# Two PSUM pairs that change roles in a selective scan, and side stages placed at other turns

## The chip, the cores and the metric

One core of a Trainium2 chip. The metric is device time in microseconds; the time before is the median of 3 runs, 2164.49 us (2160.51 to 2169.69).

## The reference, cut to what matters

The input x is 128 images of 64 x 64 positions x 4 features. A mean over a linear layer gives 64 tokens of 64 channels for each image, with a class token in front (L = 65). Then a Mamba block with a spectral feed-forward, and a mixture of 8 experts, of which 2 are taken. The part around the change is the selective scan, for 128 channels d and 48 states n:

```python
dA = einsum('bld,dn->bldn', delta, A)
dB_u = einsum('bld,bld,bln->bldn', delta, u, Bm)
dA_cumsum = exp(cumsum(dA, reversed in l, without its own step))
xs = cumsum(dB_u * dA_cumsum, axis=1) / (dA_cumsum + 1e-12)
y = einsum('bldn,bln->bld', xs, Cm) + u * D
```

Around it: two layer norms, a projection to xm and res, a convolution of 4 taps with silu, softplus for delta, a gate silu(res), the output projection; then norm, fc1 with relu, a real DFT over the tokens, a complex product with Wr and Wi, the inverse DFT, fc2; then norm, router, top 2 of 8 experts, gelu experts, and the sum.

## The kernel before, in words

The 128 images are worked in 8 blocks of 16 (NBLK). Each block has a **main part** and side stages. The main part, `iteration(i, ip, pre, post)` on every engine, runs over 48 states n; the partitions hold 16 values of the state index by 8 channels, so one of these 48 steps treats 128 (n, d) pairs for 16 images x 64 positions. Three successive steps (NG = 3) share a group g of 8 channels: du, delta and the sum of delta are the same for them, B and C differ.

For step n: DVE multiplies du by B (L1052, "product", psDU to psX) and runs the scan with a (L1061), to xs. ACT makes a (an exponential, L807) and m (a tanh, L816). POOL multiplies x by C to wz (L563) and m by wz (L570). PE adds up wz and m to psY with two sets of matmuls, add_w and add_z. xs and wz have 2 buffers, m has 3. Six of the 48 steps (BOTH = 7, 15, 23, 31, 39, 47) are done by DVE alone: the scan stays in psX, and L1071 and L1074 take the place of POOL's two.

At the start of each group PE **pulls** du: two matmuls (each recorded as two) spread the rows of 8 channels of du over 128 partitions, to the two banks of psDU. It waits for dBu_done of the step before, so for the third product of the group before; DVE waits for du_set ahead of the first product. PSUM has 8 banks: psDU 2, psX 2, psY 2, side 2.

```python
if n % NG == 0:
    g = n // NG
    at_least(pe, "dBu_done", N)
    for c in range(2):
        last = pulled(psDU[:, c, :], g, ...)
    last.then_inc(s["du_set"], 1)
side_work_at(3 * n, work, i, ip, pre, post)
if n >= 3 or post:
    add_z(i, n - 3)
side_work_at(3 * n + 1, work, i, ip, pre, post)
...
if n >= 2 or post:
    add_w(i, n - 2)
side_work_at(3 * n + 2, work, i, ip, pre, post)
```

The **side stages** of the next block (PRE: turn and h_out make the tokens, ln0 and ln2 the norms, res the gate, cv the convolution, v softplus, bc the B and C, dsum the reversed sum of delta) and of the block before (EARLY: yg, the tail of the class token, proj, x1, hx; LATE: ln3, spectral stages f, dft, mix, fc2, idft, hA, ln4, logits, hid, route, gelu, comb, pick, gate, acc, fin, out_turn, out_out) run between the steps. Each has a turn from 0 to 143 in three lists at the top of the file: turn 3n + k is the k-th of three places in step n, on each engine that has a part of that name. Every queue is strictly in order, so a stage that waits holds back what stands behind it on its engine. All side stages use the same two banks (side), one after the other. The first block's PRE and the last block's EARLY and LATE run alone.

The iterations 0 and 7 stand outside of a hardware loop of three rounds (Fori) whose body holds two iterations; so there is a jump back after the second and the fourth block of the loop ("back edge"), and the other boundaries between its blocks are straight code. SP's queue sends the DMAs: du of the next block at group 6, the sum of delta behind it, B and C from group 7 on, delta and its sum two groups ahead.

## Time and profile before

| What | Value |
|---|---|
| median of 3 runs | 2164.49 us |
| profiled execution | 2165.42 us |
| its span | 2163.6 us |
| mean granted TensorE clock | 0.705 of full speed |
| busy: PE, DVE, ACT, POOL | 69%, 78%, 64%, 77% |
| DMA, mean | 89 GB/s |

The span is what the engines' records cover; busy shares are of the span. A row of a group of instructions ends with the idle time of its engine just ahead of it and what ended that time; a row of the timeline gives the same in square brackets.

### The profile page before, as it was taken

The numbers are of one execution on the slowest core, as the hardware profiler recorded it, in microseconds if no ns is written. First come the engines' busy times: TensorE is split into PE (matmuls) and PEld (weight loads), VectorE is DVE, ScalarE is ACT, GpSimd is POOL, SyncE is SP. The second block draws the span as 40 slices with busy tenths as digits, with TensorE's granted clock in tenths as the row PEclk, the third lists the DMA queues.
The fourth block names the chain that finished last, engine by engine and source line by source line (L and its number), as shares of the span: only waits on it lengthen the run. The fifth ranks groups of instructions, "written<-read, shape, count | busy, mean of one in ns | idle before, by whom it ended". The sixth has DMA issues, their size and how long they took to land.

```text
span 2163.6 us, 32537 instructions
## 1 busy us (share of the span) xinstructions
PE 1502.8 (69%) x11694; PEld 703.8 (33%) x11694; DVE 1684.7 (78%) x1339; ACT 1390.5 (64%) x1809; POOL 1675.1 (77%) x789
## 2 busy tenths in 40 slices
PE   5375667576877767586776767767776866677775
PEld 3141124242433324242242423423242422133253
DVE  2578997889888887788878797778978889888802
ACT  3476557777486665777667774767657776567623
POOL 0489988969888787887889687886989878987810
PEclk8585558776787667776687766866687766566666
DMA  1724532434324432444424343343334343322200
GB/s 70 183 71 118 136 99 61 107 90 106 98 66 117 112 94 58 112 98 101 104 60 107 90 103 82 80 117 90 90 84 116 96 104 85 74 66 68 51 6 6
DMA packets 66846, 193.32 MB, mean 89 GB/s; under 512 B 14448, under 2 KB 22640, under 8 KB 66416
## 3 DMA queue, kind: packets, MB, share of 16 engines
q1 hardware_dynamic: 66672, 191.09, 35.8%
q8 instruction: 98, 1.61, 0.3%
q14 instruction: 76, 0.62, 0.1%
HBM read 172.96 MB, written 13.84 MB: 86 GB/s over the span
## 4 chain that ended last, share of the span: by engine, by line
PE 36%; DVE 19%; POOL 17%; issue 13%; ACT 12%; DMA 1%; POOLq 0%; DVEq 0%; SPq 0%; ACTq 0%
PE ps L1087 36%; POOL wz L563 9%; DVE xs L1061 8%; POOL m L570 5%; DVE ps L1052 4%; ACT a L807 2%; ACT m L816 2%; DVE ps L1061 1%; ACT ln L617 1%; POOL room L372 1%; DVE ps L1071 1%; DVE m L1074 1%; POOL room L377 1%; DVE room L939 1%; POOL room L381 1%
## 5 line engine op out<-in xcount | busy, mean ns | idle before, releaser
L563 POOL TENSOR_TENSOR wz<-xs,Ct 128x1024 f32<-128x1024 f32 x336 | 745.9, 2220 | 250.1 <-DVE xs L1061 170.7
L1061 DVE TENSOR_TENSOR_SCAN xs<-a,ps 128x1024 f32<-128x1024 f32 x336 | 768.0, 2286 | 126.1 <-ACT a L807 65.9
L570 POOL TENSOR_TENSOR m<-m,wz 128x1024 f32<-128x1024 f32 x336 | 792.5, 2359 | 43.4 <-ACT m L816 13.0
L816 ACT ACTIVATE m<-dsum_t,eps_col,Ahalf 128x1024 f32<-128x1024 f32 x384 | 474.5, 1236 | 316.2 <-PE ps L1087 309.1
L1052 DVE TENSOR_TENSOR ps<-ps,Bt 128x1024 f32<-128x1024 f32 x384 | 472.7, 1231 | 58.5 <-PE ps L1087 40.5
L807 ACT ACTIVATE a<-delta_t,Aneg 128x1008 f32<-128x1008 f32 x384 | 431.0, 1122 | 10.3 <-DMA delta_t<-delta_scratch 10.2
L1087 PE MATMUL ps<-m,pack 128*32 128x256 f32 x3072 | 324.4, 516 | 63.3 <-POOL m L570 61.1
L1087 PE MATMUL ps<-wz,pack 128*32 128x256 f32 x2688 | 298.5, 528 | 79.5 <-POOL wz L563 79.4
L1087 PE MATMUL ps<-du,pack 32*128 32x512 f32 x512 | 207.9, 899 | 168.1 <-DVE ps L1052 138.1
L1087 PE MATMUL ps<-room,pack 128*32 128x260 f32 (+5 forms) x1050 | 234.8, 531 | 118.4 <-ACT room L751 40.9
L1087 PEld LDWEIGHTS ps<-room,pack 128*32 128x32 f32 (+4 forms) x1050 | 114.8, 202 | 234.6 <-ACT room L751 61.8
L1087 PEld LDWEIGHTS ps<-m,pack 128*32 128x32 f32 x3072 | 88.6, 132 | 288.6 <-POOL m L570 160.9
L1087 PEld LDWEIGHTS ps<-wz,pack 128*32 128x32 f32 x2688 | 81.5, 135 | 255.7 <-POOL wz L563 158.6
L1061 DVE TENSOR_TENSOR_SCAN ps<-a,ps 128x1024 f32<-128x1024 f32 x48 | 110.2, 2296 | 32.5 <-ACT a L807 28.0
L1087 PEld LDWEIGHTS ps<-du,pack 32*128 32x128 f32 x512 | 51.8, 247 | 243.5 <-DVE ps L1052 192.0
L791 ACT ACTIVATE x_end<-xs 128x16 f32<-128x16 f32 x336 | 72.8, 217 | 60.7 <-DVE xs L1061 60.0
L1087 PE MATMUL ps<-room,pick 24*128 24x260 bf16 x128 | 37.4, 398 | 70.3 <-DVE room L939 60.2
L1087 PE MATMUL ps<-pack,room 65*128 65x66 f32 (+2 forms) x624 | 67.0, 260 | 26.6 <-DVE room L901 13.3
L1087 PEld LDWEIGHTS ps<-pack,room 65*128 65x128 f32 (+2 forms) x624 | 62.5, 182 | 38.9 <-DVE room L901 17.4
L1071 DVE SCALAR_TENSOR_TENSOR ps<-m,ps 128x1024 f32<-128x1024 f32 x48 | 59.0, 1229 | 9.6 <-ACT m L816 7.6
L939 DVE TENSOR_TENSOR room<-ps,room 128x520 f32<-128x520 f32 x64 | 43.2, 684 | 28.6 <-PE ps L1087 14.5
L1087 PE MATMUL ps<-tokd,room 128*128 128x128 f32 x256 | 61.9, 406 | 4.7 <-DVE H L858 4.7
(190 smaller groups left out, 1593.8 us busy)
## 6 DMA issues: line engine op xcount, KB each, us to landing
delta_t<-delta_scratch SPq DMA_DIRECT2D x128, 520.0 KB, 4.8
dsum_t<-dsum_scratch SPq DMA_DIRECT2D x128, 520.0 KB, 6.4
Bt<-bc_scratch SPq DMA_DIRECT2D x24, 520.0 KB, 8.0
Ct<-bc_scratch SPq DMA_DIRECT2D x24, 520.0 KB, 8.0
room<-x_dram SPq DMA_DIRECT2D x16, 512.0 KB, 6.4
delta_scratch<-room SPq DMA_DIRECT2D x8, 520.0 KB, 6.4
dsum_scratch<-room SPq DMA_DIRECT2D x8, 520.0 KB, 5.7
bc_scratch<-room SPq DMA_DIRECT2D x8, 390.0 KB, 3.1
```

Of the source, the lines that this page charges most:

```text
L372: eng.tensor_tensor(s_abs[h], s_exp[h], s_abs[h], ALU.subtract).then_inc(s[f"soft_step{h}"], 1)
L377: eng.tensor_tensor(s_log[h], s_abs[h], s_log[h], ALU.add).then_inc(s[f"soft_step{h}"], 1)
L563: pool.tensor_tensor(img(wz[:, p, :], GRID), img(xs[:, p, :], GRID), head(Ct[:, ip, n % NG, :]), ALU.mult).then_inc(s["w_done"], 1)
L570: pool.tensor_tensor(m[:, n % 3, :], m[:, n % 3, :], wz[:, p, :], ALU.mult)\
L791: act.activation(x_end[:, p, n, :], xs[:, n % 2, GRID - 1::GRID], ACT.Copy, scale=2.0)\
L807: act.activation(a[:, n % 2, :, 1:GRID], img(delta_t[:, g % 2, :])[:, :, 1:GRID], ACT.Exp, scale=Aneg[:, n:n + 1]).then_inc(s["a_ready"], 1)
L816: act.activation(img(m[:, n % 3, :], GRID), head(dsum_t[:, g % 2, :]), ACT.Tanh, scale=Ahalf[:, n:n + 1], bias=eps_col[:, 3:4]).then_inc(s ...
L939: dve.tensor_tensor(two(hid[:, r % 4, :]), pair(r + 1, final(b))[:, :, 0:Q], two(hid[:, r % 4, :]), ALU.mult)\
L1052: dve.tensor_tensor(img(flat(psX), GRID), img(flat(psDU), GRID), head(Bt[:, ip, n % NG, :]), ALU.mult)\
L1061: dve.tensor_tensor_scan(to, a[:, p, :, :].rearrange("p e l -> p (e l)"), flat(psX), 0.0, ALU.mult, ALU.add).then_inc(s["x_done"], 1)
L1071: dve.scalar_tensor_tensor(flat(psX), m[:, n % 3, :], 1.0, flat(psX), ALU.add, ALU.mult)\
L1087: return pe.matmul(o, lhsT, rhs, start=start, stop=stop, skip_group_check=True)
```

## The change

The names psDU and psX go. Both pairs are now scan0 and scan1, and a group's number says which one holds du (du_banks) and which one x (x_banks). The third product of a group is written in place, to the banks of du, and its scan reads it there. So the other pair is free once the scan of the second step (or, if DVE does that step alone, its last product) is done, and PE pulls du of the next group into it. The pull stands in step 3g + 2, behind add_z and the second side place, ahead of add_w. The pull for the first group of the next block stands in step 47 of the block before. pads (two memsets on DVE) waits also for the sum of delta of the block before, and goes to turn 24. Nearly all turns change.

```diff
-EARLY = """yg:3 tail_U:0 tail_A:3 tail_dBu:5 tail_a:5 tail_ax:2 tail_x:2 tail_z:2 tail_y:10 yg_last:12 proj:14 x1:16
-    hx:11 hx_b:21""".split()
-PRE = """pads:12 turn:19 h_out:21 ln0_c:19 ln0_s:22 ln0_v:22 ln0_r:23 ln0_d:23 ln0_x:19 ln2_c:26 ln2_s:27 ln2_v:29
-    ln2_r:28 ln2_d:30 ln2_a:30 res0:29 res0_t:33 res0_g:31 res1:35 res1_t:34 res1_g:33 cv0_a:38 cv0_b:38
-    cv0_t:38 cv0_u:38 cv1_a:41 cv1_b:41 cv1_t:43 cv1_u:42 v0:46 v0_abs:46 v1:46 v1_abs:47 v_exp:48 v0_rnd:46
...
-    v1_du:44 bc1:52 bc1_out:51 dsum:49 d_last:58""".split()
-LATE = """ln3_c:64 ln3_s:65 ln3_v:65 ln3_r:65 ln3_d:66 f0_a:68 f0_b:69 f0_out:70 dft0:72 dft0_out:71 mix0:72
...
-    fc21:85 fc21_out:84 idft:85 hA:87 ln4_c:88 ln4_s:90 ln4_v:91 ln4_r:90 ln4_d:90 logits:93 logits_out:91
-    hid0:94 hid0_out:94 route0:95 hid1:94 hid1_out:95 route1:95 hid2:95 hid2_out:95 route2:95 hid3:96
-    hid3_out:96 route3:95 gelu0:96 pair_exp:96 route4:96 route5:96 comb0:99 comb0_out:98 comb1:103
...
-    hid7_out:124 gelu1:131 pick4:131 gate4:131 pick5:132 gate5:131 pick6:137 gate6:135 pick7:137 gate7:136
-    acc1_a:139 acc1_b:142 fin1:143 out_turn:143 out_out:143""".split()
+EARLY = """yg:5 tail_U:7 tail_A:5 tail_dBu:6 tail_a:9 tail_ax:4 tail_x:4 tail_z:4 tail_y:11 yg_last:14 proj:16 x1:18
+    hx:13 hx_b:20""".split()
+PRE = """pads:24 turn:19 h_out:22 ln0_c:22 ln0_s:23 ln0_v:22 ln0_r:23 ln0_d:24 ln0_x:19 ln2_c:26 ln2_s:25 ln2_v:26
+    ln2_r:25 ln2_d:26 ln2_a:26 res0:27 res0_t:26 res0_g:27 res1:30 res1_t:30 res1_g:29 cv0_a:34 cv0_b:34
+    cv0_t:34 cv0_u:35 cv1_a:39 cv1_b:39 cv1_t:40 cv1_u:39 v0:43 v0_abs:42 v1:43 v1_abs:45 v_exp:45 v0_rnd:43
...
+    v1_du:48 bc1:46 bc1_out:48 dsum:56 d_last:61""".split()
+LATE = """ln3_c:63 ln3_s:64 ln3_v:64 ln3_r:66 ln3_d:66 f0_a:69 f0_b:70 f0_out:72 dft0:71 dft0_out:73 mix0:74
...
+    fc21:82 fc21_out:84 idft:85 hA:87 ln4_c:85 ln4_s:88 ln4_v:88 ln4_r:88 ln4_d:88 logits:90 logits_out:90
+    hid0:91 hid0_out:92 route0:95 hid1:91 hid1_out:94 route1:95 hid2:94 hid2_out:96 route2:95 hid3:94
+    hid3_out:97 route3:95 gelu0:97 pair_exp:97 route4:96 route5:96 comb0:100 comb0_out:100 comb1:102
...
+    hid7_out:123 gelu1:129 pick4:128 gate4:127 pick5:130 gate5:131 pick6:133 gate6:131 pick7:133 gate7:132
+    acc1_a:138 acc1_b:143 fin1:143 out_turn:143 out_out:143""".split()
...
-        psDU, psX, psY, side = ps[:, 0:2, :], ps[:, 2:4, :], ps[:, 4:6, :], ps[:, 6:8, :]
+        scan0, scan1, psY, side = (ps[:, 2 * k:2 * k + 2, :] for k in range(4))
+        def du_banks(n):
+            return (scan0, scan1)[n // NG % 2]
+        def x_banks(n):
+            return (scan0, scan1)[(n // NG + (n % NG < NG - 1)) % 2]
...
+                if not isinstance(b, int) or b >= 1:
+                    dve.wait_ge(s["dsum_ready"], b)
                 dve.memset(h2[:, :, 0:DCONV - 1], 0.0).then_inc(s["pads_zeroed"], 1)
...
-                    dve.tensor_tensor(img(flat(psX), GRID), img(flat(psDU), GRID), head(Bt[:, ip, n % NG, :]), ALU.mult)\
+                    dve.tensor_tensor(img(flat(x_banks(n)), GRID), img(flat(du_banks(n)), GRID), head(Bt[:, ip, n % NG, :]), ALU.mult)\
...
+            def pull_du(i, ip, g):
+                for c in range(2):
+                    last = pulled(du_banks(NG * g)[:, c, :], g, (g // 4 + c) % 4, head(du[:, ip, :])[:, c * HI:(c + 1) * HI, :])
+                last.then_inc(s["du_set"], 1)
             def iteration(i, ip, pre, post):
-                pe.wait_ge(s["du_moved"], (i + 1) * 48)
                 for n in range(DST):
-                    N = i * DST + n
-                    if n % NG == 0:
-                        g = n // NG
-                        at_least(pe, "dBu_done", N)
-                        for c in range(2):
-                            last = pulled(psDU[:, c, :], g, (g // 4 + c) % 4, head(du[:, ip, :])[:, c * HI:(c + 1) * HI, :])
-                        last.then_inc(s["du_set"], 1)
+                    g = n // NG
                     side_work_at(3 * n, work, i, ip, pre, post)
                     if n >= 3 or post:
                         add_z(i, n - 3)
                     side_work_at(3 * n + 1, work, i, ip, pre, post)
+                    if n % NG == NG - 1 and (g + 1 < ND or pre):
+                        if on_pool(n - 1):
+                            pe.wait_ge(s["x_done"], i * DST + n)
+                        else:
+                            pe.wait_ge(s["once_done"], both_count(i, n - 1))
+                        if g + 1 < ND:
+                            pull_du(i, ip, g + 1)
+                        else:
+                            pe.wait_ge(s["du_moved"], i * 48 + 96)
+                            pull_du(i + 1, 1 - ip, 0)
...
             side_work_alone(PRE, work, 0, 0)
+            pe.wait_ge(s["du_moved"], 48)
+            pull_du(0, 0, 0)
```

## Rows read from the trace of the kernel before

A step n of the 48 is called a state here and below.

**Rows 1.** The page: span, busy time by engine, shares of the chain that ended last.
```profile
span 2163.6 us, 32537 instructions
...
PE 1502.8 (69%) x11694; PEld 703.8 (33%) x11694; DVE 1684.7 (78%) x1339; ACT 1390.5 (64%) x1809; POOL 1675.1 (77%) x789
...
PE 36%; DVE 19%; POOL 17%; issue 13%; ACT 12%; DMA 1%; POOLq 0%; DVEq 0%; SPq 0%; ACTq 0%
```

**Rows 2.** Groups by line, whole span: xcount | busy us, mean ns | idle before, releasers.
```profile
L563 POOL TENSOR_TENSOR wz<-xs,Ct 128x1024 f32<-128x1024 f32 x336 | 745.9, 2220 | 250.1 <-DVE xs L1061 170.7 <-PE ps L1087 75.8 <-issue 3.6
...
L1061 DVE TENSOR_TENSOR_SCAN xs<-a,ps 128x1024 f32<-128x1024 f32 x336 | 768.0, 2286 | 126.1 <-ACT a L807 65.9 <-POOL wz L563 34.2 <-DVE room L1035 2.1
...
L570 POOL TENSOR_TENSOR m<-m,wz 128x1024 f32<-128x1024 f32 x336 | 792.5, 2359 | 43.4 <-ACT m L816 13.0
...
L1052 DVE TENSOR_TENSOR ps<-ps,Bt 128x1024 f32<-128x1024 f32 x384 | 472.7, 1231 | 58.5 <-PE ps L1087 40.5 <-DMA Bt<-bc_scratch 1.1
...
L1061 DVE TENSOR_TENSOR_SCAN ps<-a,ps 128x1024 f32<-128x1024 f32 x48 | 110.2, 2296 | 32.5 <-ACT a L807 28.0
```

**Rows 3.** The waits, whole span: us in total, times, longest us.
```profile
DVE ps L1052 <- PE ps L1087: 40.5, 33, 8.5
```

**Rows 4.** Timeline, DVE: start us, us, instruction [idle before]; the products that waited longest.
```profile
78.12 1.23 DVE L1052 TENSOR_TENSOR ps<-ps,Bt 128x1024 f32<-128x1024 f32 x1 [8.50 <-PE ps L1087]
...
812.35 1.23 DVE L1052 TENSOR_TENSOR ps<-ps,Bt 128x1024 f32<-128x1024 f32 x1 [6.72 <-PE ps L1087]
...
1320.58 1.23 DVE L1052 TENSOR_TENSOR ps<-ps,Bt 128x1024 f32<-128x1024 f32 x1 [6.37 <-PE ps L1087]
```

**Rows 5.** Timeline, PE, at a straight boundary, then at a back edge.
```profile
1063.69 1.13 PE L1087 MATMUL ps<-du,pack 32*128 32x512 f32 x4
...
1318.27 2.07 PE L1087 MATMUL ps<-du,pack 32*128 32x512 f32 x4 [5.32 <-issue]
...
1322.03 1.92 PE L1087 MATMUL ps<-du_twice,pack 128*128 128x64 f32 x8
```

**Rows 6.** Timeline, ACT and POOL, first work after the same back edge.
```profile
1319.23 0.23 ACT L796 ACTIVATE u_last<-u 128x16 f32<-128x16 f32 x1 [5.22 <-issue]
...
1326.01 2.19 POOL L563 TENSOR_TENSOR wz<-xs,Ct 128x1024 f32<-128x1024 f32 x1 [11.88 <-PE ps L1087]
```

**Rows 7.** Timeline, states 6 to 10 of one block: PE, DVE, POOL.
```profile
1095.24 7.74 PE L1087 MATMUL ps<-tokd,room 128*128 128x128 f32 x32
...
1104.88 2.29 DVE L1061 TENSOR_TENSOR_SCAN ps<-a,ps 128x1024 f32<-128x1024 f32 x1 [4.12 <-ACT a L807]
...
1110.58 0.76 DVE L881 SCALAR_TENSOR_TENSOR room<-ln,pack,ps 128x520 f32<-128x520 f32 x1 [0.67 <-ACT ps L623]
...
1120.39 0.74 DVE L887 SCALAR_TENSOR_TENSOR ln<-ln,pack,ps 128x520 f32<-128x520 f32 x1
...
1111.16 1.29 POOL L527 TENSOR_TENSOR x<-ln 128x520 f32<-128x520 f32 x1 [3.35 <-ACT ln L624]
```

**Rows 8.** Timeline, DVE, states 15 and 16: softplus rounding, sum of delta.
```profile
1149.74 0.81 DVE L928 TENSOR_SCALAR room<-room 128x520 f32<-128x520 f32 x2 [2.18 <-ACT room L732]
...
1159.95 3.45 DVE L954 TENSOR_TENSOR_SCAN room<-room,not_last 128x1040 f32<-128x1040 f32 x1 [3.14 <-POOL room L381]
```

**Rows 9.** Timeline, states 24 to 26, spectral stages: POOL, DVE.
```profile
1199.18 2.19 POOL L563 TENSOR_TENSOR wz<-xs,Ct 128x1024 f32<-128x1024 f32 x1 [3.94 <-PE ps L1087]
...
1201.81 2.29 DVE L1061 TENSOR_TENSOR_SCAN xs<-a,ps 128x1024 f32<-128x1024 f32 x1 [2.40 <-ACT a L807]
...
1207.64 2.29 DVE L1061 TENSOR_TENSOR_SCAN xs<-a,ps 128x1024 f32<-128x1024 f32 x1 [2.27 <-ACT a L807]
```

**Rows 10.** Timeline, state 32, routing: DVE, POOL.
```profile
1240.67 0.17 DVE L1023 TENSOR_SCALAR room<-room 65x16 f32<-65x16 f32 x1 [1.57 <-ACT room L778]
...
1246.23 2.17 POOL L563 TENSOR_TENSOR wz<-xs,Ct 128x1024 f32<-128x1024 f32 x1 [13.32 <-DVE xs L1061]
```

**Rows 11.** Timeline, DVE, state 47 (its own m times x).
```profile
1311.72 1.23 DVE L1071 SCALAR_TENSOR_TENSOR ps<-m,ps 128x1024 f32<-128x1024 f32 x1 [1.11 <-ACT m L816]
```

More of the change, by code:

```diff
@@ L326, in final @@
             return isinstance(b, int) and b == NBLK - 1
-        pairs = (side, psDU, psX, psY)
+        pairs = (side, scan0, scan1, psY)
         def pair(k, alone):
@@ L1059, in iteration @@
                     dve.wait_ge(s["dBu_done"], N + 1)
-                    to = xs[:, p, :] if on_pool(n) else flat(psX)
-                    dve.tensor_tensor_scan(to, a[:, p, :, :].rearrange("p e l -> p (e l)"), flat(psX), 0.0, ALU.mult,
+                    to = xs[:, p, :] if on_pool(n) else flat(x_banks(n))
+                    dve.tensor_tensor_scan(to, a[:, p, :, :].rearrange("p e l -> p (e l)"), flat(x_banks(n)), 0.0, ALU.mult,
                                            ALU.add).then_inc(s["x_done"], 1)
@@ L1065, in iteration @@
                         dve.wait_ge(s["x_done"], N + 1)
-                        dve.tensor_scalar(x_end[:, ip, n, :], flat(psX)[:, GRID - 1::GRID], 2.0, None, ALU.mult)\
+                        dve.tensor_scalar(x_end[:, ip, n, :], flat(x_banks(n))[:, GRID - 1::GRID], 2.0, None, ALU.mult)\
                             .then_inc(s["end_done"], 1)
```

12 lines of the change are left out of this document (6 added, 6 removed).

## The prediction

> **What bounds the kernel now.** I read the page first. The profiled execution took 2165.42 us, its span is 2163.6 us, so 1.8 us lie around the span; the median of the runs shown, 2164.49 us, is 0.04% away, and I put the sum on either alike. About 0.5% (11 us) is what a measurement of this kernel can tell from no change. DVE is busy 78% and POOL 77% [rows 1], and no engine is full. The chain that ended last is spread over PE (36%), DVE, POOL, ACT and "issue": it is a chain of hand-offs, not one saturated engine.
>
> The groups by line say why [rows 2]. A state costs DVE a product (1.231 us) and a scan (2.286 us), and costs POOL two products (2.220 and 2.359 us), 4.58 us. DVE may be only two states ahead, because xs and wz have two buffers. So where DVE runs free it is soon held by POOL, and time is lost only where the one is stopped long enough for the other to run dry. POOL sat idle 250.1 us ahead of L563, 170.7 of them for a scan of DVE and 75.8 for PE (a wz that PE had not yet added up); DVE's scans waited 65.9 + 28.0 us for a of ACT. These waits are the store from which a gain can come.
>
> **The pull.** The du of a group of three states is spread by PE into psDU, after the third product of the group before has read it. DVE waited for pulls 33 times, 40.5 us in all [rows 3]. Three of these are large [rows 4]: 8.50 us ahead of the very first product, and 6.72 and 6.37 us. What is left, 40.5 - 8.50 - 6.72 - 6.37 = 18.9 us, is 30 waits of 0.6 us on average. The change gives a pull a product and a scan to hide behind (1.23 + 2.29 = 3.5 us) in place of a scan; a pull takes 1.13 to 2.07 us [rows 5], so it is hidden unless PE comes late to it.
>
> Term 1, the first pull: it still waits for the copy of du after the first block's own stages. Nothing is hidden there: 0 us saved.
>
> Term 2, the two large waits. They lie at the back edge of the hardware loop. PE is idle 5.32 us by "issue" [rows 5], ACT 5.22 us [rows 6]: every engine jumps. Only then does PE pull (2.07 us) and DVE start. DVE had ended at 1311.72 + 1.23 + 1.23 = 1314.2 [rows 11]; with a jump like ACT's or PE's it is ready at 1319.4 to 1319.5, and it started at 1320.58 [rows 4]. Taking the pull ahead of the jump thus saves 1.1 us there, 1.0 as I take it, twice: 2 us. The bounds are 0 and, if DVE's own jump costs nothing, 6.4 + 6.7 = 13 us; I take the low value since two other engines show the jump. The Trainium skill, "Runtime: NRT & Kernel Launch", section "Instruction fetch mechanics", says that a taken branch whose target isn't in the fetched window stalls until it has been fetched; each sequencer fetches for itself. By that rule the wait stays on DVE and the sum is mine; without it 11 us more would be saved. The trace agrees with the rule as far as the two idle times of 5.2 and 5.3 us go.
>
> Term 3, the 30 small waits: at most 18.9 us. Those that fall while POOL works without a pause give nothing, because DVE would only wait two states later for wz. POOL was busy 77% [rows 1]; about a quarter is left, so I take 5 us, with bounds 0 and 18.9.
>
> The in-place third product costs nothing: the scan that writes back to the banks it reads takes 2.296 us against 2.286 to xs [rows 2]. The new wait of PE (for scan n-1) has add_w(n-2) and all side stages behind it. wz of state n needs that add and needs scan n, which ends 3.5 us after scan n-1; pull and add (2.07 + about 1 us) fit with 0.4 us to spare, so I cost it at nothing. If PE comes 1 us late at every pull, POOL pays up to 0.6 us at 16 pulls a block. du_moved, which PE now awaits one state before the block ends, SP sends at group 6 of 16 (L438), some 28 states earlier: nothing. The new wait of pads for the sum of delta is on DVE itself, long past: nothing, two memsets move with it.
>
> **The side stages**, by the place where they are seen in one block; the post stages run beside 7 of the 8 blocks, and so do the pre stages; the first pre and the last post stand alone and keep their order.
>
> Term 4, boundary. tail_U (PE) leaves turn 0 for 7. At the back edge it ended at 1322.03 + 1.92 and stood, with the pull, ahead of the adds for which POOL waited until 1326.01 [rows 5, 6]; product and scan had ended at 1320.58 + 1.23 + 2.29 = 1324.1. So up to 1.9 us of POOL's start. At a straight boundary the pull takes 1.13 us. In state 47 the m that DVE needs came 1.11 us late [rows 11], because the accumulation acc1_a sat ahead of PE's adds; gate7, its input, moves from turn 136 to 132. I take 1.2 us x 7 = 8 us; bounds 0 and (1.9 + 1.1) x 7 = 21. In return yg (3 to 5) and tail_a (5 to 9) come later, and proj (14 to 16) stands ahead of the pull of state 5, so the product of state 6 may wait 2 us; scan 6 would have waited for POOL there.
>
> Term 5, states 6 to 16. h_out goes from 21 to 22, behind a of state 7: the wait of 4.12 us [rows 7] (28.0 us in 7 times, [rows 2]) goes. But behind it the same chain stands: turn on PE (7.74 us), h_out, the first norm, and x0, for which POOL waits 3.35 us before it can finish state 6 [rows 7]. Against it ln2 and res are drawn together: ln0_d 23 to 24, ln2_d 30 to 26, res0_g 31 to 27. From the end of ln0_d (1110.58 + 0.76) to ln2_d at 1120.39 went 9.05 us [rows 7], with two states of DVE between; now one scan is between. The sum of delta moves from 49 to 56 and loses its wait of 3.14 us, while the rounding moves from 46 to 43, a state earlier, and may wait longer than its 2.18 us [rows 8]. Gains and losses are of one size; I take 0, with bounds of -2 and +2 us a block, 14 us either way.
>
> Term 6, spectral stages (68 to 91). One hand-off a slot, mix0 at 74 in place of 72, so that add_w no longer stands behind two stages. POOL waited 3.94 us for it, DVE 2.40 and 2.27 us for a [rows 9]. The PE and ACT work of the two halves is the same and ln4 must come two states earlier, so most of it is met again there: 1 us x 7 = 7 us; bounds 0 and (2.40 + 2.27) x 7 = 33.
>
> Term 7, routing. hid0 to hid3 start at 91 in place of 94, and gelu0 and pair_exp at 97 stand behind a of state 32. Here DVE is alone on the path: POOL waits 13.32 us for its scan, and DVE itself 1.57 us for pair_exp [rows 10]. That wait goes: 1.6 x 7 = 11 us; bounds 0 and twice that.
>
> **Sum:** 2 + 5 + 8 + 0 + 7 + 11 = 33 us; 2165.4 - 33 = 2132 us.
>
> **The rivals.**
> A, only the pulls count: terms 4 to 7 cancel each other. Then 2 us and up to 18.9 us are saved, 2144 to 2163, about 2148 us. For it: the stages are the same work, each wait is met by another. Against it: the waits in terms 6 and 7 lie where an engine ran dry.
> B, nothing is won: DVE comes earlier and waits for wz; and the pulls behind proj and the turn stage are late, so that the pull waits come back. 2160 us. For it: DVE's small pull waits are short against the 250.1 us of POOL. Against it: POOL is idle 23% of the span.
> C, slower: the norm and the gates in states 8 to 10. If the hand-off of 9.05 us keeps its length, DVE stands 9.05 - 2.29 = 6.8 us ahead of ln2_d, and loses 3.7 us more to the rounding that is a state earlier; against it stand the removed 4.12, 0.67 and 3.14 us. That is 10.5 - 7.9 = 2.6, and 3 us a block with the gates: 7 x 3 = 21, about 2186 us if nothing else is won. It decides if the wait ahead of L887 exceeds some 4 us in each block. Against it: two table loads of ACT and two states stood within the 9 us.
> D, more than forecast: terms 3 and 6 near their upper ends, 2105 us or less. Little speaks for all of them at once, as the waits of POOL and DVE overlap.
>
> **How the numbers follow.** The forecast has 0.47, A 0.17, B 0.15, C 0.15, D 0.06. Faster by over 0.5% (under 2153.7) is the forecast, D and nearly all of A: 0.70; within 0.5%: 0.15; slower by over 0.5%: 0.15. The forecast's own range is 2112 to 2146 (term 5 at its lower end gives 2146; term 6 up 20 gives 2112). The range must reach to A and B and leaves out C and the far part of D: 2105 to 2168.
>
> **What would show it.** Right: waits of L1052 for PE at 8.5 us plus little; back edges with about 5.2 us of "issue" on DVE; L1023 without a wait for ACT; POOL's 13.32 us shorter by 1.6; wz waiting less for PE than 75.8 us. C shows as waits ahead of L887 and L928 that grew by more than 3 us. A shows as the same period from state 7 to 47 as before. The forecast is wrong if L1052 still waits over 15 us for PE after the first pull, or if POOL's idle time ahead of L563 stays at 250 us.

## The result and the profile after

The changed kernel is **slower**: 2194.57 us (median of 4 runs, 2193.09 to 2195.45) against 2166.49 us for the kernel before beside it, a ratio of 1.0135 with a 95% interval of 1.012 to 1.0149. The forecast was 2132 us, in a range of 2105 to 2168. So 28 us were lost where 33 were to be won. The profiled execution took 2193.09 us and its span is 2191.3 us. One of the ten runs of the kernel e12 below took 2306.75 us at a granted clock of 0.528, where its other nine lie between 2147.42 and 2167.03 us; it is left out of e12's ratio, and without it e12's median is 2156.09 us.

The page of the changed kernel: span, busy time by engine, shares of the chain that ended last.
```profile
span 2191.3 us, 32520 instructions
...
PE 1502.8 (69%) x11694; PEld 712.4 (33%) x11694; DVE 1709.3 (78%) x1339; ACT 1381.6 (63%) x1802; POOL 1673.7 (76%) x789
...
PE 27%; DVE 23%; POOL 18%; issue 16%; ACT 15%; DMA 1%; POOLq 0%; DVEq 0%; SPq 0%; ACTq 0%
```
PE and POOL are busy as long as before [rows 1]. DVE is 24.6 us busier with the same 1339 instructions; the last section comes back to this. No engine is full, so the loss is again in hand-offs.

The groups by line of the changed kernel. Eight to ten lines were added above these: L563 is now L571, L570 L578, L1052 L1062, L1061 L1071, L1071 L1081, L887 L897, L1023 L1033.
```profile
L571 POOL TENSOR_TENSOR wz<-xs,Ct 128x1024 f32<-128x1024 f32 x336 | 732.2, 2179 | 267.3 <-DVE xs L1071 183.0 <-PE ps L1097 73.9 <-issue 9.1
...
L1071 DVE TENSOR_TENSOR_SCAN xs<-a,ps 128x1024 f32<-128x1024 f32 x336 | 768.2, 2286 | 136.7 <-ACT a L815 85.2 <-POOL wz L571 25.5 <-DVE room L1045 2.1
...
L1062 DVE TENSOR_TENSOR ps<-ps,Bt 128x1024 f32<-128x1024 f32 x384 | 472.3, 1230 | 73.9 <-PE ps L1097 52.8 <-issue 5.1 <-DMA Bt<-bc_scratch 0.8
...
L1071 DVE TENSOR_TENSOR_SCAN ps<-a,ps 128x1024 f32<-128x1024 f32 x48 | 110.2, 2296 | 5.3 <-ACT a L815 0.2
...
L1081 DVE SCALAR_TENSOR_TENSOR ps<-m,ps 128x1024 f32<-128x1024 f32 x48 | 59.0, 1229 | 31.4 <-ACT m L824 29.7
...
L897 DVE SCALAR_TENSOR_TENSOR ln<-ln,pack,ps 128x520 f32<-128x520 f32 x8 | 6.0, 756 | 23.4 <-ACT ps L635 23.4
...
L1033 DVE TENSOR_SCALAR room<-room 65x16 f32<-65x16 f32 x8 | 1.3, 165 | 5.1 <-ACT room L786 5.1
```
And the waits of the same kernel (us in total, times, longest us):
```profile
DVE ps L1062 <- PE ps L1097: 52.8, 15, 8.0
```
Read against [rows 2, 3]: the product waited for pulls 33 times and 40.5 us; now it waits only 15 times, but 52.8 us. The waits did not go, they gathered in a few places. POOL's idle time ahead of wz grew from 250.1 to 267.3 us, where the prediction needed it to fall. The 32.5 us ahead of the scans in place fell to 5.3, but one instruction later, ahead of L1081, which waits for m of ACT, 9.6 us grew to 31.4. After the first pull, 14 waits are left, two in each of seven blocks: 2.3 to 3.2 us ahead of the product of state 6, and 3.6 to 3.8 ahead of that of state 27. The in-place product itself costs nothing: 1230 ns, and 2296 ns for its scan, as in [rows 2].

**Where in a block.** The time from scan to scan on DVE, summed over stretches of states, as a mean over the 2nd to 7th block (us; worked out from the starts of the scans in the timeline of DVE; the first block takes 227.8 us in both kernels):

| states | 0-7 | 7-15 | 15-23 | 23-31 | 31-47 | 47-next | block |
|---|---|---|---|---|---|---|---|
| before | 39.0 | 40.5 | 44.5 | 40.0 | 78.9 | 9.7 | 252.6 |
| changed | 35.6 | 50.8 | 38.7 | 45.8 | 77.3 | 8.9 | 257.3 |

4.7 us a block are lost: 10.3 more in states 7 to 15, to which work of states 15 to 23 moved (5.8 less there), and 5.8 more in states 23 to 31. The boundary is 0.8 us shorter, where Term 4 took 1.2, and the first states 3.4.

The timeline of DVE of the changed kernel, the scan of state 4 and then states 6 to 10, in the block of [rows 7]. The first line is the block's first product.
```profile
1074.79 1.23 DVE L1062 TENSOR_TENSOR ps<-ps,Bt 128x1024 f32<-128x1024 f32 x1
...
1098.19 2.29 DVE L1071 TENSOR_TENSOR_SCAN xs<-a,ps 128x1024 f32<-128x1024 f32 x1 [2.36 <-POOL wz L571]
...
1108.46 1.23 DVE L1062 TENSOR_TENSOR ps<-ps,Bt 128x1024 f32<-128x1024 f32 x1 [2.32 <-PE ps L1097]
...
1119.57 1.23 DVE L1081 SCALAR_TENSOR_TENSOR ps<-m,ps 128x1024 f32<-128x1024 f32 x1 [3.62 <-ACT m L824]
...
1129.78 0.76 DVE L897 SCALAR_TENSOR_TENSOR ln<-ln,pack,ps 128x520 f32<-128x520 f32 x1 [2.16 <-ACT ps L635]
```
PE in the same stretch: proj (yg times w_out), x1, the pull, two adds, and the turn stage.
```profile
1102.75 3.53 PE L1097 MATMUL ps<-yg,w_out_half 32*64 32x260 f32 x32 [1.19 <-DVE yg L993]
1106.21 1.14 PE L1097 MATMUL ps<-x,pack 128*128 128x260 f32 x4
1107.28 1.13 PE L1097 MATMUL ps<-du,pack 32*128 32x512 f32 x4
1108.34 0.64 PE L1097 MATMUL ps<-wz,pack 128*32 128x256 f32 x8
1108.80 0.61 PE L1097 MATMUL ps<-m,pack 128*32 128x256 f32 x8
1109.34 7.73 PE L1097 MATMUL ps<-tokd,room 128*128 128x128 f32 x32
```
PE works without a pause from proj to the end of the turn stage, and everything on which the next stages of the block depend comes out of that queue. The turn stage starts 1109.34 - 1074.79 = 34.6 us after the block's first product. Before it was 1095.24 [rows 7] less 1065.06, the start of that block's first product, which is 30.2 us. The wait of 4.12 us for a of state 7 [rows 7] is gone as forecast. Its place was taken by 2.32 + 3.62 us in the same two states.

### The profile page after: what moved, and what is told of

It is laid out like the page before. It is cut to its first block, busy times and chain, and to the rows that moved or that the text cites. A ratio compares the mean times of both kernels' runs of the same rounds, so it can differ in the third digit from the quotient of the medians.

```text
span 2191.3 us, 32520 instructions
## 1 busy us (share of the span) xinstructions
PE 1502.8 (69%) x11694; PEld 712.4 (33%) x11694; DVE 1709.3 (78%) x1339; ACT 1381.6 (63%) x1802; POOL 1673.7 (76%) x789
## 3 DMA queue, kind: packets, MB, share of 16 engines
q1 hardware_dynamic: 66672, 191.09, 34.7%
## 4 chain that ended last, share of the span: by engine, by line
PE 27%; DVE 23%; POOL 18%; issue 16%; ACT 15%; DMA 1%; POOLq 0%; DVEq 0%; SPq 0%; ACTq 0%
PE ps L1097 26%; DVE xs L1071 10%; POOL wz L571 10%; DVE ps L1062 5%; POOL m L578 5%; ACT m L824 3%; ACT a L815 2%; ACT L623 2%; DVE ps L1071 1%; DVE ps L1081 1%; ACT ln L625 1%; POOL room L385 1%; ACT L824 1%; DVE m L1084 1%; DVE yg L993 1%
## 5 line engine op out<-in xcount | busy, mean ns | idle before, releaser
L571 POOL TENSOR_TENSOR wz<-xs,Ct 128x1024 f32<-128x1024 f32 x336 | 732.2, 2179 | 267.3 <-DVE xs L1071 183.0
L1071 DVE TENSOR_TENSOR_SCAN xs<-a,ps 128x1024 f32<-128x1024 f32 x336 | 768.2, 2286 | 136.7 <-ACT a L815 85.2
L578 POOL TENSOR_TENSOR m<-m,wz 128x1024 f32<-128x1024 f32 x336 | 805.4, 2397 | 48.6 <-ACT m L824 20.2
L1062 DVE TENSOR_TENSOR ps<-ps,Bt 128x1024 f32<-128x1024 f32 x384 | 472.3, 1230 | 73.9 <-PE ps L1097 52.8
L1097 PE MATMUL ps<-wz,pack 128*32 128x256 f32 x2688 | 283.5, 504 | 63.1 <-POOL wz L571 62.8
L1097 PE MATMUL ps<-du,pack 32*128 32x512 f32 x512 | 217.7, 932 | 135.3 <-DVE xs L1071 115.7
L1097 PE MATMUL ps<-room,pack 128*32 128x260 f32 (+5 forms) x1050 | 229.9, 544 | 55.7 <-DVE room L902 22.6
L1097 PEld LDWEIGHTS ps<-m,pack 128*32 128x32 f32 x3072 | 93.7, 132 | 312.7 <-POOL m L578 212.2
L1097 PEld LDWEIGHTS ps<-wz,pack 128*32 128x32 f32 x2688 | 71.3, 128 | 288.0 <-POOL wz L571 152.0
L1071 DVE TENSOR_TENSOR_SCAN ps<-a,ps 128x1024 f32<-128x1024 f32 x48 | 110.2, 2296 | 5.3 <-ACT a L815 0.2
L1097 PE MATMUL ps<-pack,room 65*128 65x66 f32 (+2 forms) x624 | 89.2, 308 | 29.3 <-ACT room L690 22.7
L1097 PEld LDWEIGHTS ps<-pack,room 65*128 65x128 f32 (+2 forms) x624 | 84.5, 235 | 41.8 <-ACT room L690 27.7
L1081 DVE SCALAR_TENSOR_TENSOR ps<-m,ps 128x1024 f32<-128x1024 f32 x48 | 59.0, 1229 | 31.4 <-ACT m L824 29.7
```

The costliest lines, as they stand in the source:

```text
L571: pool.tensor_tensor(img(wz[:, p, :], GRID), img(xs[:, p, :], GRID), head(Ct[:, ip, n % NG, :]), ALU.mult).then_inc(s["w_done"], 1)
L578: pool.tensor_tensor(m[:, n % 3, :], m[:, n % 3, :], wz[:, p, :], ALU.mult)\
L1062: dve.tensor_tensor(img(flat(x_banks(n)), GRID), img(flat(du_banks(n)), GRID), head(Bt[:, ip, n % NG, :]), ALU.mult)\
L1071: dve.tensor_tensor_scan(to, a[:, p, :, :].rearrange("p e l -> p (e l)"), flat(x_banks(n)), 0.0, ALU.mult, ALU.add).then_inc(s["x_done"], 1)
L1081: dve.scalar_tensor_tensor(flat(x_banks(n)), m[:, n % 3, :], 1.0, flat(x_banks(n)), ALU.add, ALU.mult)\
L1097: return pe.matmul(o, lhsT, rhs, start=start, stop=stop, skip_group_check=True)
```

## The experiments

The medians of the kernel before, run beside these, lie between 2163.52 and 2166.49 us. Differences below are of medians; where two kernels ran beside different runs of the kernel before, they carry up to 3 us from that. The ratios are free of it and differ from the medians by some us in places. A difference within two overlapping intervals is not told from none.

| kernel | median us | ratio to before (95%) |
|---|---|---|
| e1 roles, early pull, old places | 2175.31 | 1.0050 (1.0035 to 1.0064) |
| e2 new places, old roles and pull | 2204.79 | 1.0188 (1.0167 to 1.0209) |
| e3 changed, PRE list old | 2195.31 | 1.0136 (1.0118 to 1.0155) |
| e4 changed, LATE list old | 2184.50 | 1.0091 (1.0071 to 1.0111) |
| e5 roles, late pull, old places | 2161.53 | 0.9987 (0.9976 to 0.9998) |
| e6 changed, EARLY list old | 2170.20 | 1.0027 (1.0014 to 1.0041) |
| e7 changed, LATE from logits on old | 2200.04 | 1.0156 (1.0140 to 1.0171) |
| e8 changed, late pull | 2206.18 | 1.0186 (1.0170 to 1.0201) |
| e9 e5 with new places from ln4 on | 2153.10 | 0.9939 (0.9924 to 0.9954) |
| e10 changed, EARLY and spectral old | 2162.48 | 0.9980 (0.9965 to 0.9995) |
| e11 e10 with the late pull | 2151.13 | 0.9936 (0.9921 to 0.9950) |
| e12 changed, projection turns old | 2156.09 | 0.9969 (0.9950 to 0.9987) |
| e13 changed, only yg_last old | 2179.79 | 1.0066 (1.0048 to 1.0084) |
| e14 e12 with the spectral places old | 2146.34 | 0.9902 (0.9883 to 0.9920) |
| e15 e14 with the late pull | 2140.76 | 0.9879 (0.9864 to 0.9895) |
| e16 before, projection turns new | 2196.22 | 1.0147 (1.0122 to 1.0172) |

### The pull or the places (e1, e2)

e1 is the kernel before with all of the change but the numbers in the three lists of turns; e2 has the new numbers alone:
```
-EARLY = """yg:5 tail_U:7 tail_A:5 tail_dBu:6 tail_a:9 tail_ax:4 tail_x:4 tail_z:4 tail_y:11 yg_last:14 proj:16 x1:18
-    hx:13 hx_b:20""".split()
+EARLY = """yg:3 tail_U:0 tail_A:3 tail_dBu:5 tail_a:5 tail_ax:2 tail_x:2 tail_z:2 tail_y:10 yg_last:12 proj:14 x1:16
+    hx:11 hx_b:21""".split()
...
```
That is the head of e1's edit to the changed kernel; PRE and LATE follow in the same way. e2's edit to the changed kernel is the rest of the diff undone:
```
-        scan0, scan1, psY, side = (ps[:, 2 * k:2 * k + 2, :] for k in range(4))
+        psDU, psX, psY, side = ps[:, 0:2, :], ps[:, 2:4, :], ps[:, 4:6, :], ps[:, 6:8, :]
...
```


> The change's two PSUM pairs, in-place third product and early pull, with every turn of the kernel before. Theory P (the new places of the side stages cost the time, the roles of the pairs save a little): faster than before, 2145 to 2160 us; the product's waits for PE fall from 40.5 us to 10 to 15. Theory Q (PE's new wait for the scan of the second state holds back its adds, so POOL and ACT wait longer): 2185 to 2200 us, with POOL's wz waiting for PE over 75.8 us.

> The kernel before with the changed kernel's turns (roles and pulls as before). Theory P: as slow as the changed kernel or slower, 2190 to 2215 us. Theory Q: about as before, 2160 to 2175 us. Third possibility, that only the two together are slow: both this and the roles alone near 2166.

e1 lost 11 us, less than Theory Q had and against Theory P, and e2 lost 41 us, as Theory P had it. The new places are the large loss; the roles with the early pull lose by themselves, though they win with the new places (2204.79 to 2194.57, ratios 1.0188 to 1.0135). The waits and groups of e1:
```profile
DVE ps L1062 <- PE ps L1097: 9.3, 3, 7.8
```
```profile
L571 POOL TENSOR_TENSOR wz<-xs,Ct 128x1024 f32<-128x1024 f32 x336 | 746.0, 2220 | 257.1 <-DVE xs L1071 179.0 <-PE ps L1097 69.0 <-ACT m L824 6.2
...
L1071 DVE TENSOR_TENSOR_SCAN xs<-a,ps 128x1024 f32<-128x1024 f32 x336 | 768.0, 2286 | 155.6 <-ACT a L815 89.9 <-POOL wz L571 41.3 <-DVE room L1045 2.1
...
L1062 DVE TENSOR_TENSOR ps<-ps,Bt 128x1024 f32<-128x1024 f32 x384 | 472.5, 1230 | 40.5 <-issue 10.9 <-PE ps L1097 9.3 <-DMA Bt<-bc_scratch 1.2
```
Here the pull waits did what was forecast: 33 became 3, 40.5 us became 9.3, of which 7.8 are the first pull, and 10.9 us of "issue" took the place of the two large ones. Still the kernel is slower. The scans wait 89.9 us for a (65.9 before, [rows 2]) and POOL idles 257.1 us. The waits removed were not what bound the kernel.

### Which list (e3, e4, e6, e7)

Each is the changed kernel with one list put back to the numbers of before: PRE (e3), LATE (e4), EARLY (e6, the first edit above and no more), and of LATE only the entries from logits on (e7), whose edit begins
```
-logits:90 logits_out:90 hid0:91 hid0_out:92 route0:95 hid1:91 hid1_out:94
+logits:93 logits_out:91 hid0:94 hid0_out:94 route0:95 hid1:94 hid1_out:95
...
```

> The changed kernel with the PRE list (norms, gate, convolution, softplus, B and C, sum of delta) of before; EARLY and LATE stay new. Theory P: the 7th to 23rd state of a block, which take 89.4 us in the changed kernel and 84.5 us before, go back by about 5 us in 7 blocks: 2155 to 2165 us. Theory Q: within 5 us of 2194.6.

> The changed kernel with the LATE list (spectral stages, routing, experts) of before; EARLY and PRE stay new. Theory P: the 23rd to 31st state, 45.8 us in the changed kernel and 39.8 us before, go back by about 6 us in 7 blocks: 2150 to 2160 us. Theory Q: within 5 us of 2194.6. If the routing had gained what I forecast (1.6 us a block), 11 us less comes back, 2165.

> The changed kernel with the EARLY list (yg, tail, proj, x1, hx) of before; PRE and LATE stay new. The first 23 states of a block took 126.7 us with the old PRE list and the new EARLY, 124.2 with both old. Theory E (the later tail and projection cost 2 to 2.5 us a block): 2176 to 2182 us. Rival (EARLY and PRE were placed for each other, and either alone is no better): 2190 to 2200 us.

> The changed kernel with the second half of the LATE list (from logits on: routing, experts, output) of before; the spectral stages keep their new places. The whole LATE list back gave 2184.5 us against 2194.6. Theory F (my forecast for the routing: its new place gains 1.6 us a block): slower than the changed kernel, 2200 to 2206 us. Rival (the routing's new place costs, since PE meets it in the middle of the last norm): 2184 to 2190 us, and the spectral places then cost nothing.

EARLY is the culprit: with it old 24.4 us come back (e6). PRE costs nothing within the measurement (e3, 0.7 us, against Theory P). LATE costs 10.1 us (e4), but its routing half wins 5.5 us (e7), so that its spectral half, with ln4, costs 2200.0 - 2184.5 = 15.5 us (14 by the ratios). The routing half's interval overlaps that of the changed kernel (1.0140 to 1.0171 against 1.0120 to 1.0149), so its gain is the less certain of the two. e6 gave back more than Theory E's range, and e4 fell in none of its ranges: the stretch of states 23 to 31 went from 45.8 to 41.9 us a block, two thirds of the way to the 39.8 that was expected, and states 31 to 47 and the boundary took 2.7 us more. The two bear opposite signs within one list, and e4 alone would have hidden that.

### The place of the pull in PE's queue (e5, e8, e9)

e5 keeps the roles and the in-place product, and puts the pull where it was, at the start of step 3g. It waits there for the scan of state n-2, and nothing but its place differs from e1; the pull for the next block's first group then stands behind the jump again. e8 is the changed kernel with the pull there; e9 is e5 with the new places from ln4 on.
```
 for n in range(DST):
+    if n % NG == 0:
+        if on_pool(n - 2):
+            at_least(pe, "x_done", N - 1)
+        else:
+            pe.wait_ge(s["once_done"], both_count(i, n - 2))
+        pull_du(i, ip, n // NG)
     side_work_at(3 * n, work, i, ip, pre, post)
     ...
-    if n % NG == NG - 1 and (g + 1 < ND or pre):
-        ...
-            pull_du(i, ip, g + 1)
```


> The roles of the pairs with every turn of the kernel before, as the first run, but the pull stays where it was in PE's queue (first thing in step 3g), with its wait now for the second state of the group before. The roles with the early pull took 2175.3 us against 2164.1. Theory R (it is the early place in PE's queue that costs, as stages and adds stand behind it): 2155 to 2166 us, no slower than before, as every wait of PE is then at least as early as before. Theory S (the roles cost by themselves): 2170 to 2180 us.

> The changed kernel, all its turns, with the pull back at the start of step 3g in PE's queue. Theory R: 2180 to 2190 us. Rival (the turns were chosen with the early pull, and only fit it): 2195 to 2205 us; the old roles with these turns took 2204.8.

> The roles with the late pull, EARLY, PRE and the spectral stages of before, and new places from the last norm (ln4) on: routing, experts, output. With all old turns this was 2161.5 us. Theory F (the routing's places gain by themselves, 5.5 us as in the changed kernel, or the 1.6 us a block of my forecast): 2150 to 2157 us. Rival (they gain only behind the new spectral places): 2160 to 2168 us.

With the old places the early place costs 2175.3 - 2161.5 = 13.8 us (e1, e5; the two intervals lie far apart); with all new places it gains 2206.2 - 2194.6 = 11.6 us (e8). So Theory R held for e5 and failed for e8, where the rival came to within 1 us. The roles with the late pull change nothing that matters, -2 us. The new routing places, with ln4's, gain 8.4 us on e5 (e9), as Theory F had it.

What stands in the queue at state 27. PE of the changed kernel (dft1, pull, add_w, first part of mix1):
```profile
1219.10 3.68 PE L1097 MATMUL ps<-pack,room 65*128 65x66 f32 x16 [1.54 <-ACT room L690]
1222.71 2.07 PE L1097 MATMUL ps<-du,pack 32*128 32x512 f32 x4
1224.71 1.08 PE L1097 MATMUL ps<-wz,pack 128*32 128x256 f32 x8
1225.72 1.25 PE L1097 MATMUL ps<-room,pack 128*128 128x264 f32 x2
```
The other three engines of the same kernel, right behind:
```profile
1225.96 2.18 POOL L571 TENSOR_TENSOR wz<-xs,Ct 128x1024 f32<-128x1024 f32 x1 [3.94 <-PE ps L1097]
```
```profile
1229.33 0.86 ACT L700 ACTIVATE room<-ps,pack 128x264 f32<-128x264 f32 x2 [4.76 <-PE ps L1097]
```
```profile
1224.83 1.23 DVE L1062 TENSOR_TENSOR ps<-ps,Bt 128x1024 f32<-128x1024 f32 x1 [3.83 <-PE ps L1097]
...
1233.21 2.29 DVE L1071 TENSOR_TENSOR_SCAN xs<-a,ps 128x1024 f32<-128x1024 f32 x1 [3.49 <-ACT a L815]
```
One queue holds four things that three engines want. dft1 runs first; the product waits for the pull behind it (3.83 us), POOL for the add behind that (3.94 us), ACT for mix1 behind both (4.76 us). As ACT makes a only after its stage, the scan then waits 3.49 us. The same chain stands in e1 at 1207.76 to 1212.50 with an ACT wait of 3.75 us and a scan wait of 3.25 us. In e5, with the late pull, ACT does not wait for mix1 and the scan does not wait for a, and the stretch of states 23 to 31 takes 39.8 us a block against 41.3 in e1. So with the old places the chain is what the early pull costs here.

With the new spectral places it is not. In e8 the pull stands behind mix1, the other waits shrink, and the product waits longer for the pull:
```profile
1237.09 1.23 DVE L1062 TENSOR_TENSOR ps<-ps,Bt 128x1024 f32<-128x1024 f32 x1 [6.97 <-PE ps L1097]
```
```profile
DVE ps L1062 <- PE ps L1097: 112.0, 41, 8.3
```
The stretch takes 46.1 us a block there, and 45.8 in the changed kernel.

### The projection turns (e12, e13, e16)

The five turns that decide when y of the block's last states is projected back, and nothing else:
```
-EARLY = """yg:5 tail_U:7 tail_A:5 tail_dBu:6 tail_a:9 tail_ax:4 tail_x:4 tail_z:4 tail_y:11 yg_last:14 proj:16 x1:18
-    hx:13 hx_b:20""".split()
+EARLY = """yg:5 tail_U:7 tail_A:5 tail_dBu:6 tail_a:9 tail_ax:4 tail_x:4 tail_z:4 tail_y:11 yg_last:12 proj:14 x1:16
+    hx:11 hx_b:21""".split()
```
e12 puts these five back in the changed kernel, e13 only yg_last; e16 gives the five new ones to the kernel before.

> The changed kernel with only yg_last, proj, x1, hx and hx_b back (12, 14, 16, 11, 21); the tail of the class token and yg keep their new places. Theory G (the 24 us of EARLY come from the projection, behind which the turn stage of PE, the tokens and the first norm follow late, and from the pull of state 6 behind it): at least half comes back, 2170 to 2182 us. Rival (they come from POOL's tail work, now between its two products of state 1): 2190 to 2200 us.

> The changed kernel with yg_last alone back at turn 12; proj stays at 16, x1 at 18, hx at 13. Theory H (DVE's yg_last behind the scan of state 4, which waits for POOL, is what makes proj late; without it PE starts proj 1.2 us earlier, of the 3.7 us that proj at 14 gains): a third of the 38 us comes back, 2178 to 2186 us. Rival (all of it is yg_last): 2156 to 2165 us. Rival (none, as proj's place behind add_z(2) sets its start): 2190 to 2198 us.

> The kernel before (old roles, old pull) with only the projection's five turns of the changed kernel (yg_last 14, proj 16, x1 18, hx 13, hx_b 20). If the later projection costs wherever it stands: 2185 to 2200 us. If it only costs with the new tail and the early pull in front of PE's stages: 2165 to 2175 us.

e12 gains 38 us and is faster than the kernel before. e16 loses 31 us. So these five of the 120 turns that changed make the loss, from both sides: without them the kernel is no slower than before, though the other parts still gain and lose against each other. Theory G named the right stages, but had at most 25 us come back. e13 gains 15 us, as Theory H had it: yg_last by itself is a bit more than a third. In it proj starts 25.6 us after the block's first product, against 27.4 in the changed kernel and 22.9 in e12 (means of seven blocks), so 1.8 of 4.5 us. No run separates proj and x1 from hx and hx_b.

The first product of e12 in the same block, and its PE:
```profile
1059.70 1.23 DVE L1062 TENSOR_TENSOR ps<-ps,Bt 128x1024 f32<-128x1024 f32 x1
```
```profile
1082.65 3.08 PE L1097 MATMUL ps<-yg,w_out_half 32*64 32x260 f32 x32
1085.66 1.14 PE L1097 MATMUL ps<-x,pack 128*128 128x260 f32 x4
1086.73 0.64 PE L1097 MATMUL ps<-m,pack 128*32 128x256 f32 x8
1087.30 1.13 PE L1097 MATMUL ps<-du,pack 32*128 32x512 f32 x4
...
1089.36 7.73 PE L1097 MATMUL ps<-tokd,room 128*128 128x128 f32 x32
```
proj starts 23.0 us after the first product, against 28.0 in the changed kernel, and the turn stage 29.7 against 34.6: proj's 5 us are carried through without a loss. (1.3 of them arise before: the block's first scan waited 0.7 us for a in e12, and 2.0 in the changed kernel.) The start of the turn stage from the block's first product, in the seven blocks that have it (us, from the timelines of PE and DVE, one profiled execution each), follows the time in the kernels that differ by these turns:

| kernel | the seven blocks | mean | median of runs |
|---|---|---|---|
| e15 | 30.7 28.7 29.9 29.5 29.0 29.5 28.9 | 29.5 | 2140.8 |
| e12 | 32.0 28.7 29.7 28.9 29.7 29.5 31.6 | 30.0 | 2156.1 |
| before | 30.8 30.9 30.2 31.3 30.2 31.5 30.2 | 30.7 | 2164 to 2166 |
| e13 | 32.5 30.8 33.9 32.4 31.9 31.4 34.0 | 32.4 | 2179.8 |
| changed | 31.1 32.8 34.6 34.7 34.5 34.3 34.5 | 33.8 | 2194.6 |
| e16 | 31.0 34.3 33.3 36.1 33.3 36.2 33.3 | 33.9 | 2196.2 |

From e12 to the changed kernel the means differ by 3.8 us, 7 x 3.8 = 26 of the 38 us; from before to e16 by 3.2 us, 22 of the 31. About 70% of the loss is there when the turn stage starts. By stretches of states, as in the table above, the changed kernel takes 6.8 us a block more than e12: 1.5 in states 0 to 7, 2.5 in 7 to 15, 1.9 in 23 to 31, and less than 1 in the rest. e16 takes 4.1 us more than the kernel before, 3.7 of them in states 0 to 7. No single wait was isolated for what comes behind the turn stage.

The start of the turn stage does not order the other kernels. In e1 it is 30.8 us, as before, and e1 is 11 us slower than before; in e14 it is 30.6, later than in e12, and e14 is 10 us faster; in the two slowest, e2 and e8, it is 32.5 and 32.7, earlier than in the changed kernel. It measures what the five turns do, and not the other parts.

A rival for the 38 us is PE's clock, which is not the same in these kernels: PE's busy time is 1465.1 us in e12 and 1502.8 in the changed kernel. But the run of e12 at the lowest clock of the nine, 0.709, took 2167.03 us, 26 less than the fastest run of the changed kernel, whose four runs had 0.704 to 0.710. For e16 the rival stands: its clock was 0.687 to 0.690, below every run of the kernel before beside it (0.700 to 0.708), and how much of its 31 us goes with that no run shows.

### The best of the parts (e10, e11, e14, e15)

e10 and e11 are the changed kernel with all of EARLY and the spectral places up to hA old, with the early and the late pull; e14 and e15 have only the five projection turns and the spectral places old. The spectral part of the edit, the same in all four:
```
-LATE = """ln3_c:63 ln3_s:64 ln3_v:64 ln3_r:66 ln3_d:66 f0_a:69 f0_b:70 f0_out:72 dft0:71 dft0_out:73 mix0:74
-    mix0_out:75 fc20:77 fc20_out:76 f1_a:77 f1_b:77 f1_out:79 dft1:78 dft1_out:80 mix1:80 mix1_out:82
-    fc21:82 fc21_out:84 idft:85 hA:87
+LATE = """ln3_c:64 ln3_s:65 ln3_v:65 ln3_r:65 ln3_d:66 f0_a:68 f0_b:69 f0_out:70 dft0:72 dft0_out:71 mix0:72
+    mix0_out:73 fc20:75 fc20_out:74 f1_a:77 f1_b:77 f1_out:76 dft1:79 dft1_out:77 mix1:80 mix1_out:81
+    fc21:85 fc21_out:84 idft:85 hA:87
```

> The changed kernel (early pull, new PRE, new places from ln4 on) with EARLY and the spectral stages of before. If the effects add, 2170.2 - 15.5 = 2155 us, faster than before. If the old spectral places want the late pull, as the roles with all old turns did, 2165 to 2172 us.

> The same with the late pull. If the early pull costs in front of old stages (14 us with all turns old): 2145 to 2155 us. If it is needed by the new PRE places (12 us gained with all turns new): 2160 to 2170 us.

> The changed kernel with the five turns of the projection and the spectral stages of before; early pull. If the effects add: 2156.8 - 15 = 2142 us. If the spectral stages only gained because the block ran late: 2155 to 2160 us.

> The same with the late pull. The late pull gained 11 us beside the old EARLY list and the old spectral places (2162.5 against 2151.1). If that comes from the spectral stages: 2135 to 2145 us, faster than the one before. If from the boundary: 2145 to 2155 us, no faster.

e14 wins 9.8 us on e12 (14 by the ratios), so the spectral places cost that much there too, as its first expectation had it. The late pull wins 11.4 us (e11 on e10), and 5.6 (e15 on e14), where the two intervals overlap. e11, e14 and e15 came close to their first expectations; e10, at 2162.48 us, in neither of its two. The rest of the new EARLY, without the five, is a gain: 16.1 us from e10 to e14, 10.4 from e11 to e15. **e15 has the lowest median**, 2140.76 us, 1.2% under the kernel before, with e14 (2146.34) not clearly behind it. Its POOL group shows idle time that has fallen below the 250.1 us of [rows 2]:
```profile
L571 POOL TENSOR_TENSOR wz<-xs,Ct 128x1024 f32<-128x1024 f32 x336 | 732.6, 2180 | 233.0 <-DVE xs L1071 182.3 <-PE ps L1097 41.7 <-issue 5.8
```
Where the sign of the pull's place comes from, the same traces show. The late pull less the early one, us a block, by the stretches of the first table (mean over the 2nd to 7th block of one profiled execution each):

| pair | 0-7 | 7-15 | 15-23 | 23-31 | 31-47 | 47-next | block |
|---|---|---|---|---|---|---|---|
| e5 less e1 (all places old) | +0.6 | -1.1 | +0.2 | -1.5 | -0.1 | -0.2 | -2.1 |
| e11 less e10 (EARLY and spectral old) | -0.3 | +0.9 | +1.0 | -3.3 | +0.9 | -1.1 | -1.8 |
| e15 less e14 (five and spectral old) | -0.1 | +0.7 | +1.0 | -2.1 | +1.0 | -0.4 | +0.1 |
| e8 less changed (all places new) | +0.5 | +0.1 | +0.8 | +0.3 | +0.5 | -1.0 | +1.3 |

With the spectral stages at their old places the late pull gains 1.5 to 3.3 us in states 23 to 31; at their new ones it gains nothing there. With PRE and the routing at their new places it costs 0.5 to 1 us in states 15 to 23 and again in 31 to 47, and gains up to 1.1 at the boundary. So the sign is set for the most part by the spectral stages.

## Why the prediction was wrong

**Term 4, the step that failed.** It took 8 us for the boundary and put this against it: "In return yg (3 to 5) and tail_a (5 to 9) come later, and proj (14 to 16) stands ahead of the pull of state 5, so the product of state 6 may wait 2 us; scan 6 would have waited for POOL there." The wait was read right, 2.32 us in the block shown. Its price was not. I asked only who waits for the pull, found DVE, and saw that DVE had slack. But x1, the turn stage, h_out, the first norm and x0 stand behind proj, in PE's queue or by what they read, and come as much later as it does: the turn stage started 4.9 us later in the changed kernel than in e12. Term 5 had even named the chain ("the same chain stands: turn on PE") with POOL waiting for its end, but did not ask when its first stage could start. The five turns cost 31 us alone (the lower clock of e16 included) and 38 us in the changed kernel. The part of Term 4 that was costed right in kind is what is left of EARLY: 10 to 16 us gained (e10 to e14, e11 to e15) where 8 were taken. Why yg_last is late can be read on DVE: at turn 14 it stands behind the scan of state 4, and that scan waited 2.36 us for POOL's wz. PE then waits for yg_last at each proj, 9.3 us in all, where it waited 0.6 before:
```profile
L1097 PE MATMUL ps<-yg,w_out_half 32*64 32x260 f32 x256 | 29.1, 629 | 9.3 <-DVE yg L993 9.3
```

**Term 6** had the wrong sign: +7 us, with nothing as its lower bound, against a cost of 9.8 to 15.5 us. I read the three waits of [rows 9] as freed by placing mix0 later, and bound them below by nothing. Waits of that size stand at state 27 now, around dft1 and mix1. It is the spectral places that cost there and not the pull: states 23 to 31 take 45.8 us with the pull early and 46.1 with it late, against 40.0 before. A bound of zero for moved work needs a reason, and there was none.

**Term 2** was right in its mechanism. With the pull ahead of the jump, DVE of the changed kernel waits there for nothing that the profile shows:
```profile
817.75 1.23 DVE L1062 TENSOR_TENSOR ps<-ps,Bt 128x1024 f32<-128x1024 f32 x1 [2.42 <-issue]
```
In e1, at the same place:
```profile
816.40 1.23 DVE L1062 TENSOR_TENSOR ps<-ps,Bt 128x1024 f32<-128x1024 f32 x1 [5.45 <-issue]
```
In e1 that is 5.45 us, beside 5.32 on PE and 5.22 on ACT [rows 5, 6], where DVE had waited 6.72: 1.3 us saved there, as the term had it. In the changed kernel the idle time is 2.42 us, and 2.66 at the second back edge, so less than the 5.2 that was forecast; over all the kernels with the early pull it lies between 2.1 and 6.0. What sets its length is not shown. The Trainium skill, "Runtime: NRT & Kernel Launch", section "Instruction fetch mechanics", has a taken branch stall until its target has been fetched. The trace agrees in so far as DVE, too, idles at the jump with nothing left to wait for.

**Term 3 and the pull "at nothing".** 28 of the 30 small waits went (e1), as forecast. But PE's new wait and the early place of the pull were costed at nothing, and with the old places they cost 13.8 us, with EARLY and the spectral places old 11.4. That pull and add "fit with 0.4 us to spare" looked at one state without side stages. In e1 the pull of 1.87 us stands ahead of mix1, for which ACT waits. In the changed kernel, with all places new, the early place gained.

**Term 5**, PRE, taken as 0: e3 gives 0.7 us. Rival C's mechanism was seen, a wait ahead of L897 of 2.16 us in the block shown and 23.4 us in all. That is under its own threshold of 4 us a block; the hand-off from ln0_d to ln2_d shrank from 9.05 to 5.3 us in the block shown (1123.73 + 0.75 to 1129.78), the wait for the rounding stayed as it was (23.7 and 23.9 us in all), and e3 shows that the PRE list decides nothing. So C named the right sign and about the right time (2186 us) from the wrong place: that was luck. **Term 7** had the right sign, 5.5 us (with overlapping intervals) to 8.4 for 11; DVE's wait for pair_exp fell from 15.3 to 5.1 us over the kernel. **Term 1** held.

The sum of the terms as the runs give them, each from the kernel nearest to the changed one: the five turns -38.5, the rest of EARLY +14, spectral -15.5, routing +5.5, PRE 0, roles and pull +10 (e2 to the changed kernel; +11.5 by the ratios). That is -24.5 us against -28 measured. The terms do not add exactly, and the pull's changes sign with the company it is in (-13.8, -11.4, -5.6, +11.6 us). The stretch of the spectral stages sets most of that sign; what the late pull costs behind the new PRE and routing places was not followed to a single wait.

Both signs that the prediction had named as its own refutation came up: L1062 waits 52.8 - 8.0 = 44.8 us for PE after the first pull, far over 15, and POOL's idle time did not fall.

## What to carry to other kernels

Cost a stage that is moved in a queue by the chain that starts behind it: find the next long stage there (here PE's turn stage), work out when it can start, and multiply by the blocks; do not stop at the engine that waits for the stage itself. Total wait on one engine is a poor measure of a change: e1 took away 31 us of pull waits (of which 11 came back as idle time at the jump) and lost 11 us. The start of one long stage, from the head of the block, showed what the projection's turns cost, in six kernels; it did not show what the pull's place and the spectral turns cost. For those the time of each stretch of states, kernel by kernel, told where the change was. Where an edit has many parts, time them apart and with each other, since a part (the early pull) can win in one arrangement and lose in the next.
